# Turning the second pair of units in row halves, with both banks evicted by ScalarE

**Trace summary.** The page is one execution under the profiler, slowest core; times in us unless marked ns, Lnnn a source line. Parts: engine busy times, 40 slices in busy tenths (PEclk is TensorE's granted clock), DMA queues, the critical chain, the costliest instruction groups (busy, mean ns, idle before and its releaser), DMA issues.

```text
span 1526.1 us, 37329 instructions
## 1 busy us (share of the span) xinstructions
PE 1478.1 (97%) x13798; PEld 1272.7 (83%) x13798; DVE 913.5 (60%) x2450; ACT 1012.5 (66%) x2958; POOL 844.1 (55%) x1400
## 2 busy tenths in 40 slices
PE   8999999999999999999999999999999998899998
PEld 7888778888889898878888888978888877777778
DVE  8566544555557655654455557654455558867774
ACT  7666677667661655777666773466666679888871
POOL 3665357676553544546666745256666755744431
PEclk9999999999999999999999999999999999999999
DMA  6223110001110200210000111110000121011000
GB/s 208 77 92 122 60 32 19 19 19 46 44 47 32 88 1 9 77 50 19 26 30 20 44 61 46 42 57 19 26 31 19 37 73 35 18 34 35 19 2 25
DMA packets 41619, 67.27 MB, mean 44 GB/s; under 512 B 8352, under 2 KB 16352, under 8 KB 41440
## 3 DMA queue, kind: packets, MB, share of 16 engines
q1 hardware_dynamic: 40848, 64.71, 13.2%
q10 hardware_dynamic: 592, 0.17, 0.0%
HBM read 59.33 MB, written 5.54 MB: 43 GB/s over the span
## 4 chain that ended last, share of the span: by engine, by line
PE 84%; DVE 5%; ACT 5%; POOL 3%; issue 2%; DMA 0%; SPq 0%; DVEq 0%; ACTq 0%; POOLq 0%
PE pG L1368 49%; PE pO L1368 13%; PE pG L1569 11%; PE pS L1368 10%; ACT P L1757 1%; DVE W L1841 1%; DVE KF L1911 1%; PE pG L1630 1%; DVE nmax L1893 1%; POOL W L2049 1%; POOL P L2038 1%; DVE full L1976 0%; ACT QF_hi L1701 0%; ACT V L1743 0%; POOL hT_lo L2129 0%
## 5 line engine op out<-in xcount | busy, mean ns | idle before, releaser
L2038 POOL TENSOR_SCALAR P<-P,rinv 112x375 f32<-112x375 f32 (+1 forms) x640 | 328.5, 526 | 235.0 <-DVE rinv L1917 234.6
L1757 ACT ACTIVATE P<-pS,nmax 112x375 f32<-112x375 f32 (+1 forms) x640 | 307.9, 496 | 102.9 <-DVE nmax L1893 102.9
L1368 PE MATMUL pG<-hT_hi,W 128*128 128x224 f32 (+2 forms) x1312 | 297.1, 305 | 5.9 <-DVE full L1976 1.4
L1770 ACT ACTIVATE PT<-pG 125x336 f32<-125x336 f32 (+1 forms) x448 | 197.1, 472 | 75.0 <-PE pG L1569 73.9
L1368 PEld LDWEIGHTS pG<-hT_hi,W 128*128 128x128 f32 x1312 | 221.2, 191 | 20.5 <-ACT whole_f L1705 4.0
L1893 DVE TENSOR_REDUCE nmax<-pS 112x1 f32<-112x375 f32 (+1 forms) x448 | 227.5, 548 | 6.9 <-PE pS L1368 5.3
L1368 PE MATMUL pG<-src,W 128*128 128x376 f32 (+1 forms) x956 | 220.3, 353 | 0.5 <-ACT whole_f L1705 0.2
L1569 PE MATMUL pG<-ident,P 112*126 112x112 f32 (+1 forms) x1472 | 209.2, 265 | 9.9 <-POOL P L2038 2.6
L1569 PEld LDWEIGHTS pG<-ident,P 112*126 112x126 f32 (+1 forms) x1472 | 153.9, 138 | 48.5 <-ACT PT L1770 8.9
L1368 PE MATMUL pG<-hT_lo,W 128*128 128x224 f32 (+2 forms) x656 | 194.2, 296 | 0.0
L1368 PEld LDWEIGHTS pG<-src,W 128*128 128x128 f32 (+1 forms) x956 | 158.0, 188 | 28.8 <-issue 25.0
(11 more groups left out here) (146 smaller groups left out, 2879.3 us busy)
## 6 DMA issues: line engine op xcount, KB each, us to landing
wraw<-wts SPq DMA_DIRECT2D x110, 256.0 KB, 2.5
src<-ctx_split SPq DMA_DIRECT2D x64, 282.0 KB, 3.0
ctx_split<-hid_lo_t SPq DMA_DIRECT2D x8, 564.0 KB, 3.8
whole_f<-wts SPq DMA_DIRECT2D x14, 256.0 KB, 6.1
V<-ctxT SPq DMA_DIRECT2D x8, 376.0 KB, 4.1
src_half<-ctx_split SPq DMA_DIRECT2D x21, 94.0 KB, 3.3
bo_b<-bo SPq DMA_DIRECT2D x10, 128.0 KB, 3.3
wraw<-wts SPq DMA_DIRECT2D x8, 64.0 KB
```

The costliest lines, as they stand in the source:

```text
L1368: return nc.tensor.matmul(o, l, r, start=first, stop=last)
L1757: ins = act.activation(o, pS[U % 4][0:T, i * n:(i + 1) * n], ACT.Exp, bias=nmax[:, r, i:i + 1], accum_out=rsum[:, r, i:i + 1])
L1770: act.activation(o[0:sh.krows, 0:n], g[0:sh.krows, 0:n], ACT.Copy).then_inc(pt_ready, 1)
L2038: ins = pool.tensor_scalar(o, o, rinv[:, r, i:i + 1], st.nscale, ALU.mult, ALU.mult)
```

**Starting point.**

| what | value |
|---|---|
| median of 3 runs | 1529.61 us (1528.1 to 1530.06) |
| the profiled execution's own time | 1528.05 us |
| its span in the profile | 1526.1 us |
| granted clock of TensorE | 1.00 |
| TensorE busy | 1478.1 us, 97% |
| ScalarE busy | 1012.5 us, 66% |
| VectorE busy | 913.5 us, 60% |
| GpSimd busy | 844.1 us, 55% |

**Reference program.**

```python
scores = jnp.einsum('bnhd,bshd->bhns', q, k) * scale
attn = jax.nn.softmax(scores, axis=-1)
out = jnp.einsum('bhns,bshd->bnhd', attn, v).reshape(B, N, HEADS * D_HEAD)
return out @ Wo + bo
```

**Patch.** In the large stages some units are no longer transposed one by one. In cross batches 0 to 6 the third and fourth unit of each slot form a pair, in the self stages the two units of each slot do (the second slot of batch 7 excepted). A pair is transposed at the end of the next slot's work, ahead of a joint matmul if there is one. Each transpose is two: rows 0 to 63 go to one bank as 64 columns, rows 64 to 111 to another bank as 48 columns. ScalarE evicts the two banks one after the other, each copy filling its columns of both units' PT. In the self stages the two banks are from the ring of three; in the cross stages they are a pair of the four score banks. A score set is now two events of two units each. The score banks go round in pairs in TensorE's order: first half of a set, second half, pair of transposes, and so on, and whoever takes a pair waits for its last user, the exponentials or both evictions.

```diff
+def one_by_one(s, b, u):
+    if STAGES[s].self_ and not STAGES[s].small:
+        return b == B - 1 and u > 1
+    return STAGES[s].small or b == B - 1 or u % 4 < 2
+
+def score_banks(pe):
+    bank_of, before, owner, pairs = {}, {}, [None] * 4, 0
+    for e in pe:
+        if e.kind == "set":
+            us = [unit_no(e.s, e.b, u) for u in half_set(e)]
+            if STAGES[e.s].small:
+                places = [(U, U % 4) for U in us]
+            else:
+                places = [(U, 2 * (pairs % 2) + j) for j, U in enumerate(us)]
+                pairs += 1
+            places = [(U, ("unit", U), n) for U, n in places]
+        elif e.kind == "turn" and not turned_in_ring(e):
+            places = [(e, ("turn", e), 2 * (pairs % 2) + e.m)]
+            pairs += e.m
+        else:
+            continue
+        before[e] = [owner[n] for _, _, n in places]
+        for key, use, n in places:
+            bank_of[key], owner[n] = n, use
+    return bank_of, before
...
-                order += (between(early, scored, 0) if scored else early) + keys
-                order += [Ev("vp", *o, 1), Ev("v", *o, 0), Ev("v", *o, 1), joint._replace(m=1)]
+                order += (between(early, singles, 0) if singles else early) + keys
+                order += [Ev("vp", *o, 1), Ev("v", *o, 0), Ev("v", *o, 1)] + pair + [joint._replace(m=1)]
             else:
-                order += (between(early, scored[:-1], 0, 1) if scored else early) + keys[:1] + scored[-1:] + keys[1:] + [joint]
+                order += (between(early, singles[:-1], 0, 1) if singles else early) + keys[:1] + singles[-1:] + keys[1:] + pair + [joint]
         else:
-            order += (between(early, scored, 0) if scored else early) + work[len(early):]
+            order += (between(early, singles, 0) if singles else early) + work[len(early):] + pair
...
-                        bank_read(pe, unit(e, us[-1]) - 4)
+                        score_banks_free(pe, e)
...
+                elif e.kind == "turn":
+                    if not turned_in_ring(e):
+                        score_banks_free(pe, e)
+                    if e.m == 0:
+                        continue
+                    pe.wait_ge(normed, turn_units(e)[-1] + 1)
+                    n = T if st.self_ else KM + 1
+                    for j, U in enumerate(turn_units(e)):
+                        for i in range(sh.G * sh.KT):
+                            a = j * sh.G * sh.KT + i
+                            for m in range(2):
+                                rows = slice(64 * m, 64 + (T - 64) * m)
+                                w = rows.stop - rows.start
+                                ins = nc.tensor.transpose(turn_bank(e._replace(m=m))[0:n, a * w:(a + 1) * w],
+                                                          probs(U)[0][rows, i * sh.krows:i * sh.krows + n], ident[rows, rows])
+                    ins.then_inc(transposed, 2)
...
+                elif e.kind == "turn":
+                    act.wait_ge(transposed, turn_units(e)[-1] + 1)
+                    turned_free(act, e)
+                    o, ps = turned_pair(e)
+                    ins = act.activation(o, ps, ACT.Copy)
+                    if e.m:
+                        ins.then_inc(pt_low, 1)
+                    else:
+                        ins.then_inc(pt_ready, 2)
```

More of the change, by code:

```diff
@@ L153, in set_of, with turn_of, turn_units, turned_in_ring @@
     return Ev("av", s, b, u // SHAPES[s].GS)
+def one_by_one(s, b, u):
+    if STAGES[s].self_ and not STAGES[s].small:
+        return b == B - 1 and u > 1
+    return STAGES[s].small or b == B - 1 or u % 4 < 2
+def turn_of(U, m=0):
+    s, b, u = UNITS[U]
+    return Ev("trans", s, b, u) if one_by_one(s, b, u) else Ev("turn", s, b, u // 2, m)
+def turn_units(e):
+    if e.kind == "trans":
+        return [unit_no(e.s, e.b, e.i)]
+    return [unit_no(e.s, e.b, 2 * e.i + j) for j in range(2)]
+def turned_in_ring(e):
+    return e.kind == "trans" or e.kind == "turn" and STAGES[e.s].self_
+def half_set(e):
+    return SHAPES[e.s].beside(e.i)[e.m]
+def sets_of(s, b, i):
+    return [Ev("set", s, b, i, m) for m in range(len(SHAPES[s].beside(i)))]
+def score_banks(pe):
[18 more added lines that the diff above has]
+    return bank_of, before
 def probs_place(U):
@@ L425, in tensor_order @@
     for n, d in enumerate(sets):
+        singles = [e for e in scored if e.kind == "trans"]
+        pair = [e for e in scored if e.kind == "turn"]
         if d.s == 5 and d.b < 3:
-            order += [held.pop(0), d]
+            order += [held.pop(0)] + sets_of(*d[1:4])
         else:
-            order.append(d)
+            order += sets_of(*d[1:4])
             if len(held) > 1:
@@ L450, in tensor_order @@
             if d.i % 2 and values_joined(*o):
-                order += (between(early, scored, 0) if scored else early) + keys
-                order += [Ev("vp", *o, 1), Ev("v", *o, 0), Ev("v", *o, 1), joint._replace(m=1)]
+                order += (between(early, singles, 0) if singles else early) + keys
+                order += [Ev("vp", *o, 1), Ev("v", *o, 0), Ev("v", *o, 1)] + pair + [joint._replace(m=1)]
             else:
-                order += (between(early, scored[:-1], 0, 1) if scored else early) + keys[:1] + scored[-1:] + keys[1:] + [joint]
+                order += (between(early, singles[:-1], 0, 1) if singles else early) + keys[:1] + singles[-1:] + keys[1:] + pair + [joint]
         else:
-            order += (between(early, scored, 0) if scored else early) + work[len(early):]
-        scored = [Ev("trans", d.s, d.b, u) for u in SHAPES[d.s].units(d.i)]
+            order += (between(early, singles, 0) if singles else early) + work[len(early):] + pair
+        scored = []
+        for u in SHAPES[d.s].units(d.i):
+            U = unit_no(d.s, d.b, u)
+            if one_by_one(d.s, d.b, u):
+                scored.append(turn_of(U))
+            elif u % 2 == 0:
+                scored += [turn_of(U, 0), turn_of(U, 1)]
         held.append(Ev("av", d.s, d.b, d.i))
@@ L501 @@
 LATER = -2.
-AHEAD = dict(ta=1.5, tb=1.5, ql=1.5, q=2.5, v=2.5, k=1.5, qk=1.5, lnt=1.5, wo=1.5, ff2=1.5, ffg=1.5, ffa=1.5, raw=1.5, trans=2.5, ao=3.5, hn=.5)
+AHEAD = dict(turn=3., ta=1.5, tb=1.5, ql=1.5, q=2.5, v=2.5, k=1.5, qk=1.5, lnt=1.5, wo=1.5, ff2=1.5, ffg=1.5, ffa=1.5, raw=1.5, trans=2.5, ao=3.5, hn=.5)
 def ahead(engine, e):
@@ L516, in duration @@
     k = e.kind
-    st = STAGES[e.s] if k in ("set", "trans", "av", "v", "wo", "scores", "norm", "ao") else None
+    st = STAGES[e.s] if k in ("set", "trans", "turn", "av", "v", "wo", "scores", "norm", "ao") else None
     if engine == "sp":
@@ L521, in duration @@
         if k == "set":
-            return 1.25 if st.self_ else .65 if st.small else 1.2 if split(e.s, e.b) else 1.75
+            return 1.25 if st.self_ else .65 if st.small else .6 if split(e.s, e.b) else .87
+        if k == "turn":
+            return .01 if e.m == 0 else .5 if st.self_ else .38
         if k == "trans":
@@ L538, in duration @@
             return .55 if st.self_ else .45
+        if k == "turn":
+            return (.5 if e.m else .6) if st.self_ else .42 if e.m else .5
         if k == "v":
@@ L552, in duration @@
             return .62 if st.small else .6
+        if k == "turn":
+            return .53 if st.self_ else .43
         if k == "ffa" and e.b == 0 and e.i in POOL_HID[e.s]:
@@ L579, in plan @@
     aos = [Ev("ao", e.s, e.b, e.i // SHAPES[e.s].per) for e in pe if e.kind == "av" and e.i % SHAPES[e.s].per == SHAPES[e.s].per - 1]
-    work = [e for e in pe if (e.kind in PIECES or e.kind == "trans") and not beside_ring(e)]
+    work = [e for e in pe if (e.kind in PIECES or turned_in_ring(e)) and not beside_ring(e)]
+    _, banks_before = score_banks(pe)
     joints = {}
@@ L605, in evicted @@
     def evicted(e):
+        if e.kind == "turn":
+            return "act", e
         if e.kind == "q" and e.s == 6:
@@ L626, in turned, with banks_free @@
     def turned(U):
-        return ("pe", Ev("trans", *UNITS[U])) if U is not None else None
+        return ("pe", turn_of(U, 1)) if U is not None else None
+    def banks_free(e):
+        return [read(n) if use == "unit" else evicted(n) for use, n in filter(None, banks_before.get(e, []))]
     def ao_of(s, b, o=0):
@@ L681, in plan @@
         elif e.kind == "set":
-            us = SHAPES[s].units(e.i)
+            us = half_set(e)
             for t in SHAPES[s].tiles(us):
@@ L689, in plan @@
                     needs += [("dve", Ev("ql", s, b // 2, t)) if s == 6 or split(s, b) else ("act", Ev("q", s, b // 2, t)), ("pool", Ev("k", s, b, t)) if s == 6 or split(s, b) else evicted(Ev("k", s, b, t))]
-            needs += [read(unit_no(s, b, u) - 4) for u in us if unit_no(s, b, u) > 3]
+            needs += banks_free(e)
+        elif e.kind == "turn":
+            needs += banks_free(e) + [("pool", Ev("norm", *UNITS[turn_units(e)[-1]]))]
         elif e.kind == "trans":
@@ L696, in plan @@
```

(73 more changed lines are left out.)

**Estimate beforehand.** The prediction took TensorE to bound the kernel nearly everywhere, busy 97% of the span: 1529.6 us less 33 saved plus 26 of waits is 1522.6, taken as 1524 us for ScalarE sometimes caught in an exponential, range 1506 to 1543.

**After the run.** Run time went up by 1.7%.

The changed kernel takes 1555.84 us (1554.44 to 1556.63, 4 runs) against 1529.68 us, a ratio of 1.0172, 95% interval 1.016 to 1.0185: slower by 26 us. Its profiled execution has a span of 1552.5 us, that of the kernel before 1526.1 us, at the same granted clock (0.998 and 1.00).

What follows compares the result with a forecast made beforehand.

Steps and rivals of the forecast that it cites:

- The saving, forecast as 33 us: TensorE's queue: half transposes running together save 24 us over 84 cross pairs and at most about 9 us over 30 self pairs.
- The 24 us forecast for the cross stages: Cross slots: six transposes take 0.39 us as halves instead of 0.68 us, saving 0.29 us for each of 84 pairs.
- The wait in the cross stages, forecast as 20 us: Second half of the following cross scores: TensorE waits 0.3 us for the pair's banks, 84 times, 25 us, less a fifth.
- 1.1 us until the evictions are done: Cross slot's end: ScalarE is through both evictions about 1.1 us after the pair's last transpose.
- 0.7 us of cover: Cross slot's end: one joint and half a score set keep TensorE busy some 0.7 us during the evictions.
- a fifth of the waits fall away: Cross stages: longer joints remove a fifth of the 25 us of waits, leaving 20 us.
- The forecast's way to a slower kernel: Cross slots: ScalarE inside an exponential when banks fill, wait 0.55 us in every slot, kernel 1542 us; chance of slower 0.35.
- a gain of 9 and a loss of 6 us: Self stages: 30 pairs save at most about 0.3 us each, 9 us; head products wait some 0.2 us, 6 us in all.

**Why the prediction was wrong.**

The forecast was a small gain, 1524 us with 1506 to 1543 as its range, and the kernel came to 1555.84 us. The mechanism was named rightly, a saving on TensorE against a wait for ScalarE's two evictions in a row; the size of the wait was wrong. In the two profiles the cross stages grew by 18.5 us where the forecast had them 4 us shorter, and the self stages by 8.1 us where it had them 3 us shorter.

**The main cause.** TensorE waits for the second of two evictions that ScalarE makes one after the other: in the cross stages the steps between the halves of the score sets, where that wait falls, grew by 39.1 us, against some 29 us saved there. With VectorE on the second bank, and TensorE's order untouched, the kernel took 1530.16 us, 25.7 us less. All of that is in the cross stages (986.0 to 960.1 us, 967.5 before the change); the self stages keep their loss, and the cross stages' gain now pays for most of it. Without pairs, but with the other engines' order as the change has it, it took 1532.41 us; with pairs in the cross stages alone 1546.92 us. Other work of ScalarE isn't the reason for the wait: it stood idle, waiting for the transposes, ahead of the evictions of 78 of the 84 cross pairs.

**The saving, forecast as 33 us.** The two halves of a transpose were priced at 0.065 us by the wider half's columns; measured are 0.059 us (twelve loads in 0.352 us, the median of the 84 cross pairs). The 24 us forecast for the cross stages came to 29.4 us, everything in them beside the two kinds of wait. With the pair at the same place but in whole rows the kernel took 1566.63 us, so the row halves themselves bring time. But not all of the 29.4: in that kernel's profile the cross stages take 991.5 us, 24.1 more than before, while the steps between halves grew by 28.1 and those ahead of sets by 6.9 us. So their rest is 10.9 us shorter with no row halves at all. The halves' own part is then some 18 us (an estimate from these sums), less than the 24 forecast. The step was right in kind; that its total came out near is in part luck.

**The wait in the cross stages, forecast as 20 us: the step that failed.** The steps between the two halves of a score set grew by 39.1 us, from 24.2 to 63.3. Two errors add up in a slot. The two times that the forecast set against each other, 1.1 us until the evictions are done and 0.7 us of cover, leave 0.4 us, and it took 0.3. And 1.1 us was short: from the joint's first load at 306.62, right behind the transposes, to the first load of the second half at 307.86 it is 1.24 us, 0.33 until ScalarE starts, 0.79 for the copies and 0.12 to TensorE. The cover was sized well, 0.64 us (306.62 to 307.26, where the usual step of 0.17 us would have put the second half). So the wait is 0.60 us in such a slot, twice the 0.3 forecast.

The forecast then let a fifth of the waits fall away where the joint matmul is longer, and that was about right. In batches 2 to 6 the step between halves is 0.53 us with the longer joint and 0.76 us with the shorter, in all but a few slots, half of them of each kind; by an estimate, 84 times 0.60 less a fifth is 40 us, close to the 39.1. What else the forecast lacked in the cross stages is the 8.8 us ahead of the sets. Of it 6.4 us are in the second slot of batch 6, where a wait for exponentials stood between the halves before (3.1 us less there now).

The forecast's way to a slower kernel, a wait of 0.55 us in every slot with ScalarE inside an exponential, was priced at 1542 us; its own terms (33 us saved, 84 times 0.55 lost, 6 in the self stages) give 1549. A wait of that size came, but not by that way: ScalarE was busy when the banks filled in only 6 of the 84 pairs.

**What the forecast's cover lacked, the entry into row halves.** Ahead of the first half transpose the load queue stands for 0.24 us. Before the change nearly the same stood ahead of the joint (0.25 us idle ahead of its load at 304.49 in the kernel before), so it isn't new, but it moved from behind the transposes, where it would have covered the evictions, to ahead of them. The kernel with the pair in whole rows has it behind them, 0.28 us from the last 112-row load to the first 64-row load, and its steps between halves sum to 52.3 us, 11.0 less. The Trainium skill, page TensorEngine Tiling (Array Packing), section Key Properties, says that changing the tiling mode drains the engine; the 0.24 us here agree with it, and so does the step of only 0.04 us (median) from the last half transpose to the next 64-row load.

**The self stages, forecast as a gain of 9 and a loss of 6 us.** They lost 8.1 us in all. After a score set the head product waits 12.0 us more, twice the 6 forecast, as two copies of 512 and 384 columns take 0.98 us where the forecast thought of 0.79. And the forecast didn't see that a pair takes two banks of the ring of three, so that it waits for the copy of the piece two before it. Behind the short transposes of a layer norm the pair's first load came on average 1.10 us after the load before it, in 11 slots, where before the scores followed after 0.31 us; that alone is 9 us. VectorE's help doesn't reach that wait: with VectorE on the second bank the self stages took 275.3 us, 1.5 more than with ScalarE alone.

**What moving the pair showed.** With the pair one or more pieces earlier and ScalarE alone, the kernel took 1597.86 us. The steps between halves fell to 19.5 us, below even the kernel before. But in ScalarE's order the last exponential then came behind both evictions and behind a copy of keys that itself waited 0.39 us for TensorE, and the steps ahead of the score sets grew from 25.6 to 85.9 us. Whether another order of ScalarE's queue would avoid it wasn't tried.

The same page of the Trainium skill, section PSUM Bottleneck, advises to use ScalarE and VectorE both to empty PSUM when tiling speeds TensorE up. The trace agrees: with both, the cross stages take 960.1 us, 7.4 less than before the change, with ScalarE alone 986.0.

**What to carry to other kernels.**

Work that leaves the bounding engine pays only if what waits for its output has cover: set the last instruction of the batch, plus the start of the evictions and all the copies that one engine makes in a row, against the work that stands before the next user of those banks, and keep the whole difference, for every occurrence. Joining two outputs so that both are ready together puts two evictions in a row behind them (0.79 us here); two engines, one bank each, shorten that (0.55 us, the median of the cross pairs). A batch that takes two banks of a ring of three also waits for the piece two before it.

**What the runs showed that was not expected.**

- Whole and half rows differ less in the end (10.8 us) than in the queue (six transposes in 0.68 us before, twelve halves in 0.36 us, 84 times in the cross stages alone). Part of the difference is where the queue stands still on its way from 112-row to 64-row loads: behind whole rows that time covers the evictions, ahead of half rows it doesn't.
- Row halves of 64 and 48 rows issue at 0.059 us for the two in cross stages, also into two different banks, against 0.088 us for a whole transpose inside a run of six (300.60 to 301.13 in the kernel before).
- An order of instructions that removed 44 us of one wait added 60 us of another, both on the same engine's queue.
